# Opening of each pass of a two-pass state-space kernel: first four rows spread by TensorE, the rest in one store

### What does this kernel compute?

```python
xz = un @ W_in[i]
xm, z = (xz[..., :E], xz[..., E:])
xc = conv_general_dilated(xm, conv_w[i], causal, 4 taps, depthwise)
xm = silu(xc + conv_b[i])
dbl = xm @ W_xp[i]                       # 8 + 16 + 16 columns
dt = softplus(dbl[..., :R] @ W_dt[i] + b_dt[i])
Bm = dbl[..., R:R + N]
Cm = dbl[..., R + N:]
dA = exp(dt[..., None] * A)
dBx = dt[..., None] * Bm[:, :, None, :] * xm[..., None]
h = dA_t * h + dBx_t                     # over all positions
y = einsum('ben,bn->be', h, C_t)
```

### What was edited?

The first four rows of a pass are no longer stored and loaded: TensorE spreads each over all partitions with a matmul against a column of the identity, and VectorE copies it into the ring. All 32 rows are stored in one transfer, and loading begins with the second pair of states. TensorE runs the second chunk's convolution after the turns of the first, ScalarE makes the turned updates of states 1 and 3 before the third chunk's normalisation, and in the first chunk of a pass the silu of the second chunk moves from slot 2 to slot 0, its rows from slot 3 to slot 1, and the third chunk's convolution from slot 4 to slots 2, 3 and 4.

```diff
@@ -36,8 +36,8 @@
 
 PE_AT = dict(dbl=0, turn_rows=1, conv=((1, 0, 0), (1, 0, 1), (2, 0, 2), (2, 0, 3), (3, 1, 0), (3, 1, 1), (4, 1, 2), (4, 1, 3)),
              gate=5, step=6, turn_x=9, back=10, out=12, centre=12, var=14, first_sums=3,
-             first_rows=3, first_conv=((4, 0, 0), (4, 0, 1), (4, 0, 2), (4, 0, 3), (4, 1, 0), (4, 1, 1), (4, 1, 2), (4, 1, 3)))
-ACT_AT = dict(first_silu=2, first_rows=3, rows=0, turned_rows=1, sums=2, visit=5, leaky=9, turned_x=9, history=12, square=13, spread=13, rstd=14,
+             first_rows=1, first_conv=((2, 0, 0), (2, 0, 1), (3, 0, 2), (3, 0, 3), (3, 1, 0), (3, 1, 1), (4, 1, 2), (4, 1, 3)))
+ACT_AT = dict(first_silu=0, first_rows=1, rows=0, turned_rows=1, sums=2, visit=5, leaky=9, turned_x=9, history=12, square=13, spread=13, rstd=14,
               scaled=((0, 6, 0), (0, 6, 1), (1, 6, 2), (1, 6, 3), (1, 7, 0), (2, 7, 1), (3, 7, 2), (3, 7, 3), (3, 8, 0),
                       (4, 8, 1), (10, 14, 0), (10, 14, 1), (11, 14, 2), (11, 14, 3), (11, 15, 0),
                       (12, 15, 1), (12, 15, 2), (13, 15, 3), (14, 1, 0), (14, 1, 1), (14, 1, 2), (14, 1, 3), (15, 3, 0), (15, 3, 1), (15, 3, 2), (15, 3, 3)),
@@ -104,7 +104,7 @@
 
         consts, filled = sem("consts"), sem("filled")
         x_loaded = [sem(f"x_loaded{b}") for b in range(NB)]
-        names = """weights_loaded small_loaded folded diagonals first_stored columns_ordered a_ready bn_stat bn_agg bn_ln_done bn_rstd bn_part
+        names = """weights_loaded small_loaded folded diagonals first_spread first_copied columns_ordered a_ready bn_stat bn_agg bn_ln_done bn_rstd bn_part
             leaky_done centred squares_ready var_ready var_ln rstd_ready history_ready normed_ready
             bias_ready bias_added conv_ready0 conv_ready1 xm_ready0 xm_ready1 z_ready0 z_ready1 zs_ready0 zs_ready1
             dbl_ready rows_ready step_ready0 step_ready1 soft_done0 soft_done1 dt_ready0 dt_ready1 dtx_made dtx_turned
@@ -251,6 +251,8 @@
             at = t % 2 * CH + k
             return un[:, at:at + CH]
 
+        first_bank = dtx_bank, prep[1], ring[2], prep[0]
+
         def bc_loaded(g):
 
             return S[f"bc_loaded{g % BC_SLOTS}"], OPEN + 16 * (g // BC_SLOTS + 1)
@@ -348,14 +350,6 @@
                 def store_bc(t):
 
                     sp.wait_ge(S["rows_ready"], OPEN + t + 1)
-                    if t in FIRST:
-                        sp.dma_start(bc_dram[t % 2][:, 0:BC_ROWS, :].rearrange("k r c -> r k c"),
-                                     xp_rows[0:BC_ROWS, :].rearrange("r (o c) -> r o c", o=1)
-                                     .to_broadcast([BC_ROWS, BC_COPIES, CH])).then_inc(S["first_stored"], 16)
-                        sp.dma_start(bc_dram[t % 2][:, BC_ROWS:DT_ROW, :].rearrange("k r c -> r k c"),
-                                     xp_rows[BC_ROWS:DT_ROW, :].rearrange("r (o c) -> r o c", o=1)
-                                     .to_broadcast([DT_ROW - BC_ROWS, BC_COPIES, CH])).then_inc(S[f"bc_stored{t % 2}"], 16)
-                        return
                     if t >= 2:
                         for i in range(BC_SLOTS):
                             sp.wait_ge(*bc_loaded((t - 1) * BC_GROUPS - 1 - i))
@@ -367,7 +361,7 @@
 
                     g = t * BC_GROUPS + i
                     if i == 0 and t in FIRST:
-                        sp.wait_ge(S["first_stored"], OPEN + 16 * (stage_of(t) + 1))
+                        return
                     if i == (1 if t in FIRST else 0):
                         sp.wait_ge(S[f"bc_stored{t % 2}"], OPEN + 16 * (t // 2 + 1))
                     if g >= BC_SLOTS:
@@ -481,6 +475,22 @@
                         last = mm(prep[1][0:ROWS, :], w_xp[:, h, :], xm[:, t % 4, h, :],
                                   start=h == 0, stop=h == HALVES - 1)
                     last.then_inc(S["dbl_ready"], 1)
+
+                def first_rows(t, r):
+
+                    if r == 0:
+                        pe.wait_ge(S["zs_ready1"], OPEN + t + 1)
+                        pe.wait_ge(S["rows_ready"], OPEN + t + 1)
+                    if r == 2:
+                        pe.wait_ge(S["zs_ready0"], OPEN + t + 1)
+                    if r == 3:
+                        pe.wait_ge(S["normed_ready"], OPEN + t + 1)
+                    mm(first_bank[r][:, :], ident[0:DT_ROW, r:r + 1].to_broadcast([DT_ROW, P]), xp_rows[0:DT_ROW, :],
+                       start=True, stop=True).then_inc(S["first_spread"], 1)
+
+                def first_copied(s, r):
+
+                    pe.wait_ge(S["first_copied"], OPEN + s * BC_ROWS + r + 1)
 
                 def step(t, h):
 
@@ -625,13 +635,16 @@
                     dbl(t0, end)
                     for h in range(HALVES):
                         step(t0, h)
-                    for k in range(TAPS):
-                        conv(t0 + 1, 0, k)
-                    turn_rows(t0, end)
+                    for r in range(BC_ROWS):
+                        first_rows(t0, r)
                     for i in range(2):
                         turn_x(t0, i)
-                    for k in range(TAPS):
-                        conv(t0 + 1, 1, k)
+                    first_copied(s, 2)
+                    turn_rows(t0, end)
+                    for h in range(HALVES):
+                        for k in range(TAPS):
+                            conv(t0 + 1, h, k)
+                    first_copied(s, 3)
                     centre(t0 + 2)
                     var(t0 + 2)
                     for q in range(COUNT[s]):
@@ -692,7 +705,7 @@
 
                         act.wait_ge(S[f"bc_stored{(t - 1) % 2}"], OPEN + 16 * ((t - 1) // 2 + 1))
                         if t in SECOND:
-                            act.wait_ge(S["first_stored"], OPEN + 16 * (stage_of(t) + 1))
+                            act.wait_ge(S["first_spread"], OPEN + BC_ROWS * (stage_of(t) + 1))
                         act.wait_ge(S["step_ready1"], OPEN + t)
                         act.wait_ge(S["brow_turned"], OPEN + t)
                     act.copy(xp_rows[:, :], prep[1][0:ROWS, :]).then_inc(S["rows_ready"], 1)
@@ -891,20 +904,21 @@
                         silu_z(t0, h)
                     rows(t0)
                     soft_visit(t0)
-                    turned_rows(t0)
                     decays(t0, 0)
+                    act.wait_ge(S["first_copied"], OPEN + s * BC_ROWS + 1)
                     spread(t0)
                     for i in range(2):
                         turned_x(t0, i)
+                    turned_rows(t0)
                     half_decay(t0, 0)
                     for n in range(1, DECAYS_AHEAD):
                         decays(t0, n)
+                        for at, of, b in AT["scaled"]:
+                            if at > of and of == n:
+                                scale(t0, n, b)
                     history(t0 + 2)
                     square(t0 + 2)
                     rstd(t0 + 2)
-                    for at, n, b in AT["scaled"]:
-                        if at > n:
-                            scale(t0, n, b)
                     for q in range(COUNT[s]):
                         ssm(s, q)
                     keep(t0 + COUNT[s] - 1, N // GROUP - 1)
@@ -1045,8 +1059,15 @@
                     for h in range(HALVES):
                         dve.tensor_scalar(D_diag[:, h, :], ident[:, :], channel_col(2, t0, h), None,
                                           ALU.mult).then_inc(S["diagonals"], 1)
-                    for h in range(HALVES):
-                        step_x(t0, h)
+                    for r in range(BC_ROWS):
+                        if r == 2:
+                            for h in range(HALVES):
+                                step_x(t0, h)
+                        dve.wait_ge(S["first_spread"], OPEN + s * BC_ROWS + r + 1)
+                        dve.tensor_copy(spread_row(t0, r), first_bank[r][:, :]).then_inc(S["first_copied"], 1)
+                    for r in range(BC_ROWS):
+                        dve.wait_ge(S["first_copied"], OPEN + s * BC_ROWS + r + 1)
+                    dve.sem_inc(bc_loaded(t0 * BC_GROUPS)[0], 16)
                     product(t0, 0)
                     for q in range(COUNT[s]):
                         ssm(s, q)
```

### Where does the old version spend its time?

How to read it: one execution, slowest core, us unless ns; L and a number is a source line. 1 busy time by engine, 2 the same in 40 slices (tenths; PEclk the granted TensorE clock), 3 DMA queues, 4 the chain that set the end, 5 groups by cost and what they waited for, 6 DMA issues and landing times. The chain is left out here.

```text
span 2539.4 us, 35805 instructions; the slowest of 8 cores (2529.6 to 2539.4 us)
## 1 busy us (share of the span) xinstructions
PE 2103.9 (83%) x10569; PEld 1330.7 (52%) x10569; DVE 2191.0 (86%) x2426; ACT 2045.9 (81%) x3966; POOL 1960.8 (77%) x1034
## 2 busy tenths in 40 slices
PE   3788888888888888888888888767888876899999
PEld 1455555555555555555555555544555555544432
DVE  4699999999999999999999999974999999277774
ACT  2889998999899899989998998847989985466660
POOL 0699999999999999999999999973999999200000
PEclk9799999999999999999999999988999998999998
DMA  5666767766776677677766776736666664000000
GB/s 157 149 157 161 165 152 162 169 161 158 166 166 154 160 169 169 154 161 168 169 153 159 168 166 153 165 75 128 154 158 167 159 152 106 9 0 1 1 1 17
DMA packets 80132, 337.55 MB, mean 133 GB/s; under 512 B 10668, under 2 KB 12868, under 8 KB 58948
## 3 DMA queue, kind: packets, MB, share of 16 engines
q1 hardware_dynamic: 79940, 335.26, 56.9%
HBM read 292.24 MB, written 42.99 MB: 132 GB/s over the span
## 5 line engine op out<-in xcount | busy, mean ns | idle before, releaser
L1097 POOL TENSOR_TENSOR hc<-work,bc_ring 128x1024 f32<-128x1024 f32 x640 | 1510.0, 2372 | 93.0 <-DVE work L966 87.1
L966 DVE TENSOR_TENSOR_SCAN work<-work,kept,bank 128x512 f32<-128x512 f32 x805 | 1001.1, 1263 | 78.9 <-issue 78.9
L536 PE MATMUL bank<-ident,hc 128*128 128x128 f32 x5120 | 678.5, 280 | 150.8 <-POOL hc L1097 147.5
L536 PEld LDWEIGHTS bank<-ident,hc 128*128 128x128 f32 x5120 | 589.0, 144 | 239.8 <-POOL hc L1097 190.4
L762 ACT ACTIVATE work<-dt_s,A_s 128x512 f32<-128x512 f32 x920 | 624.4, 714 | 1.6 <-POOL hc L1097 1.1
L1087 POOL TENSOR_TENSOR bp<-dtx,bc_ring 128x512 f32<-128x512 f32 x360 | 462.6, 1285 | 70.8 <-DMA bc_ring<-bc_rows_dram 68.3
L747 ACT ACTIVATE scaled<-dtx_T,B_T 128x256 f32<-128x256 f32 (+1 forms) x1120 | 480.3, 485 | 0.0
L521 PE MATMUL bank<-ident,scaled 128*128 128x128 f32 x2080 | 307.0, 282 | 138.2 <-DVE work L966 99.5
L521 PEld LDWEIGHTS bank<-ident,scaled 128*128 128x128 f32 x2080 | 240.1, 144 | 308.5 <-ACT scaled L747 185.6
L966 DVE TENSOR_TENSOR_SCAN work<-bank,kept,bp 128x512 f32<-128x512 f32 x315 | 399.4, 1268 | 0.0
L772 ACT ACTIVATE bank<-dt_s,A_s 128x512 f32<-128x512 f32 x360 | 244.6, 679 | 83.5 <-DVE work L966 82.5
(11 more groups left out here) (191 smaller groups left out, 2227.1 us busy)
## 6 DMA issues: line engine op xcount, KB each, us to landing
bc_ring<-bc_rows_dram SPq DMA_DIRECT2D x160, 1024.0 KB, 7.6
bc_ring<-bc_rows_dram SPq DMA_DIRECT2D x80, 768.0 KB, 7.0
bc_ring<-bc_rows_dram SPq DMA_DIRECT2D x80, 512.0 KB, 5.0
bc_rows_dram<-xp_rows SPq DMA_DIRECT2D x38, 1024.0 KB, 7.5
XS<-in_x_dram SPq DMA_DIRECT2D x32, 256.0 KB, 7.6
work<-in_x_dram SPq DMA_DIRECT2D x2, 2048.0 KB, 19.4
XO<-in_x_dram SPq DMA_DIRECT2D x1, 2048.0 KB, 9.8
bc_ring<-in_x_dram SPq DMA_DIRECT2D x1, 2048.0 KB, 28.2
```

The source lines that it names most:

```text
L536: last = mm(y_bank[h][:, b * P:(b + 1) * P], hc[:, g % HRING, h, b * P:(b + 1) * P], ident[:, :], is_transpose=True, start=n == 0 and b == ...
L966: dve.tensor_tensor_scan(slot, decay, update, kept[:, k:k + 1] if t % NJ else zero_c, ALU.mult, ALU.add).then_inc(S["scan_done"], 1)
L1097: TT(hc[:, g % HRING, :, :], work[:, g % WRING, :, :], spread_row(t, c_row(n)).rearrange("p (o c) -> p o c", o=1).to_broadcast([P, HALVES, ...
```

### What were the times without the change?

| | before |
|---|---|
| median of 3 runs | 2547.65 us (2547.0 to 2547.95) |
| the profiled execution's own time | 2541.23 us |
| its span, slowest core (core 6) | 2539.4 us |
| spans of the eight cores | 2529.6 to 2539.4 us |
| granted TensorE clock, mean of a core | 0.960 to 0.965 |
| busy: PE, DVE, ACT, POOL | 83%, 86%, 81%, 77% |

### What was expected?

VectorE's scans were taken to set a pass's pace once running. A gain of 3 us a pass, 6 us in two passes, less some 0.4 for a lower TensorE clock, gave 2542.0 us, between 2536 and 2548.

### What happened to the run time?

The edit hardly moved the run time (-0.37%).

The change made the kernel faster by a third of a percent in the runs that were set beside it: the ratio of the changed kernel to the one before is 0.9963, with a 95% interval of 0.9946 to 0.9981. That is 9.4 us of 2547.65 us, between 4.8 and 13.8 us; the medians over all 22 runs of each, disturbed ones included, are 2541.35 and 2560.39 us. In two later sets of the same two kernels the ratio was 1.0013 (0.9979 to 1.0046) and 1.0033 (1.0013 to 1.0052), so the result is not one number; why is the subject of what follows.

A forecast was written before the change was run, and what follows sets the result against it.

The forecast's parts named there:

- the removed DMA wait: Second pass opening: VectorE's 10.99 us wait for the first spread rows goes, first product near 1738, but this is not kept.
- the spreading delays the third chunk's rstd: TensorE in the opening: both convolution halves run after spreading, so the rstd ends near 1749.7 us instead of 1745.0.
- the silu and the next rows come earlier by 3 us: Second pass opening: silu at 1751.7 us instead of 1754.70, rows at about 1756.5 instead of 1759.53.
- spreading the convolution over three slots shortens nothing by itself: Third chunk's convolution on TensorE: spreading it shortens no chain by itself and delays states 3 to 5 instead.
- the next rows and state 6 stay 13.0 us apart: Second pass: TensorE's same work in another order keeps 13.0 us, so state 6's scan moves from 1772.51 to about 1769.5.
- The 3 us a pass: The gain in each pass's opening: 3 us a pass, 6 us in two passes.
- The clock: TensorE's clock after the new standstill in the opening: lower, taking some 0.4 us off the gain.
- The strongest way to a slower time: Slot 0's silu delays state 2's decay, the stop lowers the convolution's clock: 8 us a pass added, about 2558; slower 0.10.

The follow-up runs named there:

- the whole change's third set: The changed kernel, unaltered, measured a third time beside runs of the kernel before: ratio 1.0033 (1.0013 to 1.0052).

### Why was the prediction partly right and partly wrong?

The main cause, outright: on a core whose clock stays up the change shortens each of the two openings by 3 us and the kernel by 4.6 to 5.2 us (median span 2531.5 us against 2536.1, and 2531.6 against 2536.8, in two sets; the changed kernel had only 2 and 10 such cores there, but 134 in its first set, at 2532.0 us). It gains this by the earlier silu of the second chunk, not by the removed DMA wait. With only the spreading such cores took 2536.3 us against 2537.1 before, with only the slots changed 2523.6 us: the slots save 13.5 us, and the spreading added to them gives 8 us back, since it delays the rstd behind which the silu now stands (with the normalisation moved ahead of TensorE's convolution they took 2521.5 us). On top of it lies an effect twice as large as the gain: a granted TensorE clock of 0.81 for some 140 us over an opening, which costs a core about 10 us (cores with a mean clock of 0.948 to 0.958 against undisturbed ones: 2541.7 us against 2531.6 for the changed kernel, 2547.5 against 2537.1 for the old one), and the time is that of the slowest core. The first measurement, 9.4 us faster, nearly lacked it on the side of the change (2 of 136 cores). Two later ones had it on 62 of 72 and 62 of 64 of the changed kernel's cores and on 38 and 30 of 88 of the old one's, and found 0.1% (not clear of noise) and 0.3% slower.

Point by point:

- That the removed DMA wait would not be kept: right. The first product was forecast 9 us after the first rows and came after 8.8. With only the spreading changed, the first scan came 7 to 9 us earlier than before and state 6 only 0.3 us earlier (42.9 against 43.2 us).
- That the spreading delays the third chunk's rstd, since TensorE makes both halves of the second chunk's convolution after it: right in kind. From the first rows to the end of the rstd it was forecast at 20.8 us (16.1 before), and the trace has 20.8 (1747.29 - 1726.49). But the 16.1 us were those of three cores of the old kernel; the other five had 17.8 us, so that there the delay is 2.4 to 3.1 us and not 4.7. With the normalisation moved ahead of that convolution, state 6 came 2 to 4 us earlier still, on cores at full clock.
- That the silu and the next rows come earlier by 3 us: right on the cores compared, too small over all. Silu 22.7 us after the first rows (forecast 22.8, before 25.8), next rows 27.4 (forecast 27.6, before 30.6). In the mean of the eight cores the next rows came 4.3 us earlier (27.1 against 31.4 us), since five cores of before had them only after 31.8 us.
- That spreading the convolution over three slots shortens nothing by itself: right. With it back in slot 4 state 6 came after 43.0 us in the first pass, with it spread after 43.4, both at a clock of 0.81.
- That the next rows and state 6 stay 13.0 us apart, as TensorE has the same work: missed. The 13.0 us contained a stretch of 3.4 us at half clock, which only three of the eight cores had there; the other five took 11.3 us. After the change it took 12.2 to 12.4 us on three cores without such a stretch and 13.8 to 13.9 us on five with one, in the mean 13.3 us against 11.9. What made the 0.9 us at full clock isn't settled.
- The 3 us a pass: met, in part by luck. State 6 came 3.0 us earlier in the mean of the cores in the second pass (40.4 against 43.4 us), but as 4.3 us gained up to the next rows and 1.3 us lost behind them, not as 3 and nothing.
- The clock: wrong, and this is the step that failed. "I take off some 0.4 for a lower TensorE clock after the new standstill" counted the falls to half clock (1.2 GHz) beside idle time. The clock has another way down, to 0.81 while TensorE is busy, and this term, put at nothing, is 10 to 12 us a pass and core, with either sign in the difference between two kernels. The trace of before shows its size nowhere, since in that execution no core had more than 12 us of it in the first opening. The forecast's total of 5.6 us is near the gain on undisturbed cores (4.6 to 5.2) and not that of the slowest core of a run: measured were 9.4 us of gain, then 3 us and 8 us of loss (0.0013 and 0.0033 of 2547.65).
- The strongest way to a slower time was that the early silu holds back the decay for state 2's second half and that the convolution runs at a lower clock after the stop, together 8 us a pass. The first half came about: the scan of state 2's second half waited 4.29 us for that decay, and state 6 was early all the same. The second named the right victim with a wrong reason, a standstill, where the 0.81 came in busy stretches. Its sum was off too: 8 us a pass more than before is 2564 us, and not the 2558 given.

Why the first set gave 9.4 and not 5 us is not settled. In the later sets, runs of the kernel before with no core below 0.958 took 2541.1 to 2543.5 us, and those with one or more 2547.2 us and up; in the first set eleven of its 22 runs took 2545.5 to 2550.4 us and none of them less, which looks like one or a few cores in the stretch, while the changed kernel's had almost none. The slowest core of a run also gains less than the median core: with no core below 0.958, three runs of the kernel before took 2541.1 to 2543.5 us and fifteen of the changed kernel, in its first set, 2535.3 to 2543.9 us, median 2540.2. That is 1 to 3 us, so the larger part of the 9.4 us would be the stretch. The core clocks of the kernel before weren't recorded in that set, so this is argued and not shown. Nor is it shown what spared the changed kernel in that set, or which part of a fuller opening calls the stretch: all variants had it on 75% of their cores or more in the later sets, also the one with the slots alone, whose TensorE spreads nothing.

### What carries over to other kernels?

Before a wait is removed, ask what stands behind it in the order of each engine. Here an 11 us wait at the head of the opening was worth 0.3 us, and moving the silu with its table load two slots earlier, together with the rows and the convolution, 4.6 to 5.7 us a pass, because the next chunk's rows hung on the silu; the slots alone without the spreading were the better kernel on undisturbed cores (2523.6 us against 2531.6). Read a stretch on all cores before a term of a sum is taken from the profiled one: the 13.0 us here were 11.3 us on five of eight. And where TensorE's share is above 80%, as here, record the granted clock of each core with each run: compare kernels first on cores at the same clock, then count how often each one loses it.

### What did the runs show of the hardware?

The granted clock of TensorE has a level of 0.81 between full and half (the two levels of 2.4 and 1.2 GHz), which stayed for 130 to 165 us on most cores that had it, over the rest of the first chunk and the next two. In the first pass it began at 72 to 77 us on all cores in four traces of kernels that spread by TensorE (spreading alone, convolution in slot 4, normalisation first, the whole change's third set), in or just behind the second chunk's convolution, and at 90 to 91 us with the slots alone. Inside it the short falls to half went on. The Trainium skill, in "TensorE: Matmul & The Clock Gate", Part 1, tells of a peak-current limiter that takes a whole die to 13/16 of the clock when three of its cores run dense matmuls. The level agrees, 0.81. The extent agrees in the profiled execution of the slots alone (four cores of die 1 with 143 to 146 us of it, die 0 with none), but not in that of the normalisation moved ahead: in its second pass cores 0 and 1 had 136 and 139 us, cores 6 and 7 286 and 289 us, and the four between them none. There it fell on pairs of cores.

What it costs depends on how near TensorE is to the pace: chunks of 50.4 us in which it is busy for 42 us of 50 take 54.2 us at 0.81, and there it is busy for 47.
